# Small fp32 matmuls of a graph network's first row: 64-column weight tiles in pairs in place of 128-column ones

## The chip, the cores and the metric

The kernel runs on one core of one Trainium2 chip. A core has a matrix engine (PE in the profile, its weight loads listed as PEld), a vector engine (DVE), a scalar engine (ACT), a general engine (POOL), and a queue engine that issues DMAs (SP). The metric is the device time of one execution in microseconds.

## The reference

x is 8192 x 64, adj is a sparse 8192 x 8192 matrix of zeros and ones. The first layer, cut to what it computes:

```python
def lorentz_linear(x, W, b, scale):
    h = x @ W.T + b
    time = sigmoid(h[:, :1]) * exp(scale) + 1.1
    xn = h[:, 1:]
    sq = clip(sum(xn * xn, axis=-1, keepdims=True), 1e-08, None)
    s = (time * time - 1.0) / sq
    return concatenate([time, xn * sqrt(s)], axis=-1)

h = lorentz_linear(x, W, b, scale)
q = lorentz_linear(h, Wq, bq, scale_q)
k = lorentz_linear(h, Wk, bk, scale_k)
att = adj * sigmoid((2.0 + 2.0 * (qm @ k.T)) / att_scale + att_bias)   # qm: q with its first column negated
support = att @ h
x = layernorm(x + support / denorm)          # denorm from the squares of support's columns
```

The second layer is `relu([x, (adj @ x + x) / deg] @ W1 + b1)`, each row divided by its norm, added to x and normalised again.

## The kernel before

adj is cut into 16 x 16 squares of 512 x 512. There are 256 steps: step s takes square (s // 16, (s // 16 + s % 16) % 16). "Row 0" is the first 16 steps. In a step PE makes a 512 x 512 square of scores in four tiles of 128 x 512 (`score(s, t)`, lines 304 and 307, fp16), ACT puts the sigmoid over each tile (line 558), DVE multiplies it with adj (line 664, `product`), and one step later PE multiplies the result with h (`support`, line 358, fp32). From row 1 on PE also multiplies squares of adj with the first layer's output (`neighbours`, `again`, lines 370 and 384).

h, q and k are not there when row 0 begins: they are made beside it. The 8192 rows of x are taken in 8 chunks n of 1024 for h and in 16 pieces j of 512 for q and k:

- `linear_h(n)` (line 320) multiplies 8 tiles of x with W. ACT squares the result (line 567), DVE sums and inverts (`ratio_h`, lines 695 to 700), POOL takes the root (line 960), DVE scales into h (lines 707 and 709).
- `turn_h(n)` (line 327) turns a chunk of h, so that it can be the operand of the next matmuls; ACT copies it out (`rows_h`, line 573).
- `linear_qk(j)` (line 337) makes q and k of 512 rows; ACT, DVE and POOL scale them in the same way (lines 580 and 581, 719 to 725, 966, 735 to 738), ACT and POOL split them into two fp16 parts (lines 588 and 973).
- `turn_qk(j)` (line 348, fp16) turns the parts, and ACT copies them into the operands of the scores (lines 593 and 594).

No scheduler orders this: each engine runs the list that the code writes out, and waits on semaphores. On PE, step s of row 0 is

```python
for t in (0, 1): score(s, t)
...                                   # support(s - 1) here or behind the next two, by s
for t in (2, 3): score(s, t)
if s + 2 < NB: turn_qk(s + 2)
if s + 5 < NB: linear_qk(s + 5)
if s % 2 == 0 and s // 2 + 3 < NCH: turn_h(s // 2 + 3)
if s % 2 == 0 and s // 2 + 4 < NCH: linear_h(s // 2 + 4)
```

(NB is 16, NCH is 8, CH is 8, T is 4, D is 64, P is 128.) So the even steps 0 to 8 turn a chunk of h, and linear_h(4) to linear_h(7) stand in the steps 0, 2, 4 and 6. Before row 0 stand linear_h(0) to (3), turn_h(0) to (2), linear_qk(0) to (4) and turn_qk(0) and (1).

The first ten steps of row 0 use two banks of PSUM for the scores (`FOUR = 10`), so that score(s, 2) waits for the product of score(s, 0); the later ones use four. Both kernels have this.

In the profile one fp32 matmul of the code is two LDWEIGHTS and two MATMUL records, an fp16 one or a transpose is one of each. A shape like 65*128 is the rows and columns of the weight tile; a tile of 64 columns writes 64 of the 128 partitions of PSUM, and the kernel issues such tiles in pairs, one for each half (o = 0 and o = D). The scores, support, and three small fp32 jobs of the later rows already have this form: `fold_support` (line 394, 8 matmuls of 128*64 tiles over 64 columns), `turn_x1` (line 402, 4 matmuls of 128*64 tiles against the identity, over 128 columns) and `self_linear` (line 409, 4 of the same size).

Of the kernel before, what the change touches and what calls it, by code (L numbers as in the profile page):

```python
# [11 lines left out]
P = 128  # L12
N = 8192
D = 64
# [6 lines left out]
CH = 8  # L21
# [13 lines left out]
def row_of(s):  # L35
    return s // NB
# [53 lines left out]
def two_layers(nc, adj_sq, x_nat, x_t, w_t, wqk_t, w1_rows, scalars, out):  # L90
    ctx = ExitStack()
    with ctx:
        def sb(name, shape, dt=F32):
            return ctx.enter_context(nc.sbuf_tensor(name, shape, dt))
# [4 lines left out]
        def pb(name, shape, dt=F32):  # L99
            return ctx.enter_context(nc.psum_tensor(name, shape, dt))  # L100
# [5 lines left out]
        h = sb("h", [P, NT, D])  # L106
        x1 = sb("one_and_x1", [P, NT * (D + 1)])
        nb_t = sb("neighbour_t", [P, NB, S])
        ident = sb("ident", [P, P])
# [11 lines left out]
        bank = [pb(f"bank{i}", [P, 512]) for i in range(8)]  # L121
# [47 lines left out]
        xt = nb_t[0:D + 1, :, :].rearrange("p b i -> p (b i)")  # L169
        w_sb = w_lin[0:D + 1, 0:D]  # L170
        wqk_sb = w_lin[0:D + 1, D:3 * D]
        ht = x1[0:D + 1, 0:CH * P]
# [12 lines left out]
        h_bank = [bank[i] for i in (5, 2, 0, 2, 5, 2, 5, 2)]  # L185
# [104 lines left out]
        def _(pe):  # L290
# [20 lines left out]
            def linear_h(n):  # L311
                if n == 1:
                    pe.wait_ge(m["x_next"], 16)
                if n == 2:
                    pe.wait_ge(m["x_loaded"], 16)
                if h_before[n] is not None:
                    pe.wait_ge(m["h_rows_ready"], h_before[n] + 1)
                for t in range(CH):
                    c = (n * CH + t) * P
                    mm = pe.matmul(h_bank[n][:, t * D:(t + 1) * D], xt[:, c:c + P], w_sb, start=True, stop=True)  # L320
                mm.then_inc(m["lin_h_ready"], 1)

            def turn_h(n):
                pe.wait_ge(m["h_ready"], n + 1)
                for i in range(CH // 2):
                    t = n * CH + 2 * i
                    mm = pe.transpose(h_bank[n][:, i * P:(i + 1) * P],
                                      h[:, t:t + 2, :].rearrange("p t d -> p (t d)"), ident[:, :])
                mm.then_inc(m["h_t_ready"], 1)

            def linear_qk(j):
                pe.wait_ge(m["h_rows_ready"], j // 2 + 1)
                if j >= 2:
                    pe.wait_ge(m["qk_ready"], j - 1)
                for t in range(T):
                    c = (j % 2 * T + t) * P
                    mm = pe.matmul(bank[6 + j % 2][:, t * P:(t + 1) * P], ht[:, c:c + P], wqk_sb,  # L337
                                   start=True, stop=True)
                mm.then_inc(m["lin_qk_ready"], 1)

            def turn_qk(j):
# [85 lines left out]
            pe.wait_ge(m["loaded"], 16 * 4)  # L427
            pe.wait_ge(m["ones_ready"], 5)
            linear_h(0)
            linear_h(1)  # L430
            turn_h(0)
            linear_qk(0)
            linear_qk(1)
            turn_h(1)
            linear_h(2)
            linear_qk(2)
            turn_qk(0)
            linear_qk(3)
            turn_qk(1)
            turn_h(2)  # L440
            linear_h(3)
            linear_qk(4)
# [28 lines left out]
            for s in range(NB, STEPS):  # L471
# [6 lines left out]
                i, k = row_of(s) - 1, s % NB  # L478
# [592 lines left out]
```

## Time and profile before

| | us |
|---|---|
| median of 3 runs | 1476.32 |
| the three runs | 1476.32, 1472.75, 1476.32 |
| time of the profiled execution | 1476.38 |
| its span, first to last instruction | 1474.6 |
| PE busy in the span | 1426.0 |
| DVE busy | 887.3 |
| ACT busy | 843.8 |

The profiled execution takes 1.8 us more than its span. PE is busy in 97% of the span; what is not busy lies mostly in the first 140 us. The granted clock that the profile lists for PE has two levels, 1.00 and 0.50, which are 2.4 and 1.2 GHz. It lists no change ahead of 52.7 us and prints 1.00 there; the durations of the matmuls in that stretch are those of the lower level.

### The profile page before, as it was taken

How to read it: one execution, taken by the hardware profiler on the slowest of the kernel's cores; microseconds unless marked ns; L12 is line 12 of the kernel's file. 1: busy time of each engine (PE TensorE's matmuls, PEld its weight loads, DVE VectorE, ACT ScalarE, POOL GpSimd, SP SyncE). 2: the span in 40 equal slices, each digit the busy share in tenths (PEclk: the TensorE clock that was granted, in tenths of full speed). 3: DMA queues.
4: the chain of work that ended last, by engine and by line, in shares of the span. 5: the costliest groups of instructions: out<-in, count | busy, mean ns of one | idle time of the engine just before them, and what ended most of it. 6: DMA issues, size and time to landing. Idle time of an engine off the chain costs nothing.

```text
span 1474.6 us, 24435 instructions
## 1 busy us (share of the span) xinstructions
PE 1426.0 (97%) x9376; PEld 609.2 (41%) x9376; DVE 887.3 (60%) x1647; ACT 843.8 (57%) x1538; POOL 295.6 (20%) x648
## 2 busy tenths in 40 slices
PE   7988999999999999999999999999999999999993
PEld 6544444444444444444343444333333333334341
DVE  5678777676665656555564655545554554545577
ACT  3667877766675656555554545444444443445367
POOL 4343303213030303020020302003011030030057
PEclk9989999999999999999999999999999999999997
DMA  9334789779786968686776878678787777877793
GB/s 314 130 141 167 268 297 332 274 274 329 274 341 236 365 243 356 248 339 258 315 288 264 357 268 348 258 272 326 297 328 282 293 293 281 311 298 288 273 421 123
DMA packets 61851, 419.21 MB, mean 284 GB/s; under 512 B 7074, under 2 KB 11363, under 8 KB 11493
## 3 DMA queue, kind: packets, MB, share of 16 engines
q1 hardware_dynamic: 61734, 417.64, 74.2%
q8 instruction: 74, 1.21, 0.3%
q14 instruction: 43, 0.35, 0.1%
HBM read 415.52 MB, written 2.10 MB: 283 GB/s over the span
## 4 chain that ended last, share of the span: by engine, by line
PE 87%; issue 5%; DVE 3%; POOL 2%; ACT 1%; DMA 0%; POOLq 0%; SPq 0%; DVEq 0%; ACTq 0%
PE bank L358 29%; PE bank L304 14%; PE bank L307 14%; PE bank L370 14%; PE bank L384 14%; POOL one_and_x L973 1%; DVE h L807 1%; POOL degree L960 1%; PE bank L394 1%; DVE neighbour_t L747 0%; POOL relu_sums L966 0%; PE bank L409 0%; PE bank L402 0%; DVE q_row_swapped L816 0%; DVE x_of_row L817 0%
## 5 line engine op out<-in xcount | busy, mean ns | idle before, releaser
L558 ACT ACTIVATE bank<-bank,score_constants 128x512 f32<-128x512 f32 x1024 | 707.1, 749 | 537.4 <-PE bank L307 536.9
L664 DVE TENSOR_TENSOR product<-bank,adjacency_ring 128x512 f32<-128x512 f32 x1024 | 664.2, 689 | 280.0 <-ACT bank L558 279.0
L358 PE MATMUL bank<-product,h 128*64 128x512 f32 x2048 | 484.1, 594 | 0.0
L304 PE MATMUL bank<-q_stack,k_stack 128*64 128x512 f16 x2048 | 395.2, 383 | 3.1 <-DVE product L664 3.0
L307 PE MATMUL bank<-q_row_swapped,k_stack 128*64 128x512 f16 x2048 | 394.4, 382 | 0.0
L384 PE MATMUL bank<-adjacency_ring,one_and_x 128*64 128x512 f32 x1088 | 254.3, 592 | 0.1
L747 DVE TENSOR_TENSOR neighbour_t<-bank,neighbour_t 128x512 f32<-128x512 f32 x129 | 88.9, 691 | 260.0 <-PE bank L384 260.0
L370 PE MATMUL bank<-adjacency_ring,one_and_x 128*64 128x512 f32 x960 | 226.0, 592 | 0.0
L358 PEld LDWEIGHTS bank<-product,h 128*64 128x64 f32 x2048 | 144.2, 138 | 195.3 <-issue 150.3
L917 POOL TENSOR_TENSOR work_a<-support_nat 128x256 f32<-128x256 f32 x15 | 9.2, 612 | 914.3 <-ACT support_nat L517 914.3
L304 PEld LDWEIGHTS bank<-q_stack,k_stack 128*64 128x64 f16 x2048 | 116.6, 110 | 151.3 <-issue 60.2
L307 PEld LDWEIGHTS bank<-q_row_swapped,k_stack 128*64 128x64 f16 x2048 | 116.8, 111 | 140.4 <-issue 64.8
L384 PEld LDWEIGHTS bank<-adjacency_ring,one_and_x 128*64 128x64 f32 x1088 | 77.0, 137 | 146.6 <-issue 146.6
L370 PEld LDWEIGHTS bank<-adjacency_ring,one_and_x 128*64 128x64 f32 x960 | 67.4, 137 | 138.6 <-issue 138.6
L966 POOL TENSOR_TENSOR relu_sums<-relu_sums,plus_half 128x8 f32<-128x8 f32 x16 | 26.3, 1642 | 46.0 <-DVE relu_sums L725 46.0
L320 PE MATMUL bank<-w_folded,neighbour_t 65*128 65x64 f32 x128 | 24.9, 381 | 5.5 <-DMA w_folded<-wqk_t 5.5
L320 PEld LDWEIGHTS bank<-w_folded,neighbour_t 65*128 65x128 f32 x128 | 24.8, 297 | 5.5 <-DMA w_folded<-wqk_t 5.5
L337 PE MATMUL bank<-w_folded,one_and_x 65*128 65x128 f32 x128 | 23.4, 342 | 3.0 <-DVE one_and_x L738 1.7
L904 POOL TENSOR_TENSOR work_a<-work_a 128x128 f32<-128x128 f32 (+4 forms) x75 | 21.8, 291 | 11.0 <-issue 0.6
L904 POOL TENSOR_TENSOR work_b<-work_b 128x128 f32<-128x128 f32 (+4 forms) x75 | 21.7, 289 | 10.7 <-issue 0.2
L550 ACT ACTIVATE k_stack<-h,x_of_row 128x64 f32<-128x64 f32 x64 | 22.7, 426 | 1.7 <-POOL x_of_row L947 1.7
L337 PEld LDWEIGHTS bank<-w_folded,one_and_x 65*128 65x128 f32 x128 | 20.5, 245 | 4.5 <-issue 2.8
(131 smaller groups left out, 629.6 us busy)
## 6 DMA issues: line engine op xcount, KB each, us to landing
adjacency_ring<-adj_sq SPq DMA_DIRECT2D x392, 1024.0 KB, 6.9
x_of_row<-x_nat SPq DMA_DIRECT2D x16, 128.0 KB, 4.8
x<-product SPq DMA_DIRECT2D x16, 128.0 KB, 1.9
neighbour_t<-x_t SPq DMA_DIRECT2D x1, 1560.0 KB
neighbour_t<-x_t SPq DMA_DIRECT2D x2, 260.0 KB
w_rows_sb<-w_rows SPq DMA_DIRECT2D x1, 193.0 KB, 13.0
w_folded<-wqk_t SPq DMA_DIRECT2D x1, 32.5 KB
w_folded<-w_t SPq DMA_DIRECT2D x1, 16.2 KB
```

The costliest lines, as they stand in the source:

```text
L304: pe.matmul(to[o:o + D, :], kst[:, c + o:c + o + D], q1[:, i * S:(i + 1) * S], start=True, stop=False)
L307: mm = pe.matmul(to[o:o + D, :], kst[:, c + o:c + o + D], q2[:, i % 2, :], start=False, stop=True)
L320: mm = pe.matmul(h_bank[n][:, t * D:(t + 1) * D], xt[:, c:c + P], w_sb, start=True, stop=True)
L337: mm = pe.matmul(bank[6 + j % 2][:, t * P:(t + 1) * P], ht[:, c:c + P], wqk_sb, start=True, stop=True)
L358: mm = pe.matmul(acc_sup[o:o + D, :], h[:, j * T + t, :], prod[s % 2][:, t, :], start=k == 0 and t < 2, stop=k == NB - 1 and t >= 2)
L370: mm = pe.matmul(acc_nb[o:o + D, :], with_one(j * T + t), ring[:, n, t, :], start=j == 0 and t < 2, stop=j == i - 1 and t >= 2)
L384: mm = pe.matmul(again_acc(n)[o:o + D, :], with_one(j * T + t), ring[:, slot(place), t, :], start=at == SUMS[n][0] and t < 2, stop=at == S ...
L558: act.activation(of[:, :], of[:, :], ACT.Sigmoid, bias=cst[:, 6:7], scale=cst[:, 5:6]).then_inc(att_ready[t], 1)
L664: dve.tensor_tensor(prod[s % 2][:, t, :], score_bank(s, t)[:, :], ring[:, slot(n), t, :], ALU.mult)\
L747: dve.tensor_tensor(nb_t[:, i, :], again_acc(n)[:, :], nb_t[:, i, :], ALU.add)\
L904: then(pool.tensor_tensor(dst, buf[:, :, 0:w], buf[:, :, w:2 * w], ALU.add))
L966: pool.tensor_tensor(fqk[j % 2], vqk[j % 2], phalf[:, 0:2 * T].rearrange("p (t c) -> p t c", c=2), ALU.pow)\
```

## The change

`linear_h` and `linear_qk` cut each tile of 128 rows into two weight tiles of 64 columns, which write the lower and the upper half of the partitions: twice as many matmuls, each over as many columns as before. `turn_h`, which turned two tiles of 64 columns side by side with one transpose instruction, multiplies each tile on its own with the identity: 8 ordinary fp32 matmuls for a chunk in place of 4 transposes. `turn_qk` stays as it is. What stands where in PSUM, the waits and all other engines' lists are the same. "Four late score banks" in the change's name is the `FOUR = 10` that both kernels have.

```diff
             def linear_h(n):
 ...
                 for t in range(CH):
                     c = (n * CH + t) * P
-                    mm = pe.matmul(h_bank[n][:, t * D:(t + 1) * D], xt[:, c:c + P], w_sb, start=True, stop=True)
+                    for o in (0, D):
+                        mm = pe.matmul(h_bank[n][o:o + D, t * D:(t + 1) * D], xt[:, c + o:c + o + D], w_sb,
+                                       start=True, stop=True)
                 mm.then_inc(m["lin_h_ready"], 1)
 
             def turn_h(n):
                 pe.wait_ge(m["h_ready"], n + 1)
-                for i in range(CH // 2):
-                    t = n * CH + 2 * i
-                    mm = pe.transpose(h_bank[n][:, i * P:(i + 1) * P],
-                                      h[:, t:t + 2, :].rearrange("p t d -> p (t d)"), ident[:, :])
+                for i in range(CH):
+                    o = D * (i % 2)
+                    mm = pe.matmul(h_bank[n][o:o + D, i // 2 * P:(i // 2 + 1) * P], h[:, n * CH + i, :], ident[:, :],
+                                   start=True, stop=True)
                 mm.then_inc(m["h_t_ready"], 1)
 
             def linear_qk(j):
 ...
                 for t in range(T):
                     c = (j % 2 * T + t) * P
-                    mm = pe.matmul(bank[6 + j % 2][:, t * P:(t + 1) * P], ht[:, c:c + P], wqk_sb,
-                                   start=True, stop=True)
+                    for o in (0, D):
+                        mm = pe.matmul(bank[6 + j % 2][o:o + D, t * P:(t + 1) * P], ht[:, c + o:c + o + D], wqk_sb,
+                                       start=True, stop=True)
                 mm.then_inc(m["lin_qk_ready"], 1)
```

On PE, at the end of step 0 of row 0, this stands before the change (turn_qk(2), linear_qk(5), turn_h(3), linear_h(4), then the first scores of step 1; "128x64" is what a matmul writes, in partitions x columns, and x8 counts the matmuls of the code):

```order
L348 MATMUL bank<-ident,one_and_x 128x128 x8
L337 MATMUL bank<-w_folded,one_and_x 128x128 x4
L327 MATMUL bank<-ident,h 128x128 x4
L320 MATMUL bank<-w_folded,neighbour_t 128x64 x8
L304 MATMUL bank<-q_stack,k_stack 64x512 x2
```

and this with it, at the same place:

```order
L351 MATMUL bank<-ident,one_and_x 128x128 x8
L340 MATMUL bank<-w_folded,one_and_x 64x128 x8
L329 MATMUL bank<-ident,h 64x128 x8
L321 MATMUL bank<-w_folded,neighbour_t 64x64 x16
L304 MATMUL bank<-q_stack,k_stack 64x512 x2
```

Nothing changed places; the three middle entries have twice the matmuls, each half as wide in partitions. Lines behind 320 have moved down by two or three.

At the start of the program PE's list before the change is (linear_h(0) and (1), turn_h(0), linear_qk(0) and (1), turn_h(1), linear_h(2), linear_qk(2), turn_qk(0)):

```order
L320 MATMUL bank<-w_folded,neighbour_t 128x64 x16
L327 MATMUL bank<-ident,h 128x128 x4
L337 MATMUL bank<-w_folded,one_and_x 128x128 x8
L327 MATMUL bank<-ident,h 128x128 x4
L320 MATMUL bank<-w_folded,neighbour_t 128x64 x8
L337 MATMUL bank<-w_folded,one_and_x 128x128 x4
L348 MATMUL bank<-ident,one_and_x 128x128 x8
```

and with it:

```order
L321 MATMUL bank<-w_folded,neighbour_t 64x64 x32
L329 MATMUL bank<-ident,h 64x128 x8
L340 MATMUL bank<-w_folded,one_and_x 64x128 x16
L329 MATMUL bank<-ident,h 64x128 x8
L321 MATMUL bank<-w_folded,neighbour_t 64x64 x16
L340 MATMUL bank<-w_folded,one_and_x 64x128 x8
L351 MATMUL bank<-ident,one_and_x 128x128 x8
```

Here too only the number and the width of the matmuls differ. The lists of DVE, ACT and POOL have as many entries as before, in the same order.

## Rows read from the trace of the kernel before

**Rows 1.** The page, busy time of the engines (share of the span), instructions.

```profile
PE 1426.0 (97%) x9376; PEld 609.2 (41%) x9376; DVE 887.3 (60%) x1647; ACT 843.8 (57%) x1538; POOL 295.6 (20%) x648
```

**Rows 2.** Stretches: length, busy time of each engine, granted clock, DMA.

```profile
93.70:103.90 10.20, 10.20 (x42) 6.41 (x42) 5.80 (x19) 4.46 (x10) 2.75 (x2) 0.50 0.32 104
...
141.50:1455.60 1314.10, 1307.34 (x8638) 532.03 (x8634) 775.29 (x1311) 743.63 (x1308) 224.15 (x577) 1.00 0.78 299
```

**Rows 3.** Timeline, PE, end of step 0: start, lasting, instruction, records.

```profile
44.24 2.02 PE L337 MATMUL bank<-w_folded,one_and_x 65*128 65x128 f32 x8
46.05 1.06 PE L327 MATMUL bank<-ident,h 128*128 128x128 f32 x4
46.90 3.52 PE L320 MATMUL bank<-w_folded,neighbour_t 65*128 65x64 f32 x16
50.35 0.64 PE L304 MATMUL bank<-q_stack,k_stack 128*64 128x512 f16 x2
```

**Rows 4.** Timeline, PE, end of step 4; in brackets idle time before and releaser.

```profile
76.97 0.61 PE L348 MATMUL bank<-ident,one_and_x 128*128 128x128 f16 x8 [1.02 <-issue]
77.83 1.13 PE L337 MATMUL bank<-w_folded,one_and_x 65*128 65x128 f32 x8 [0.26 <-DVE one_and_x L738]
78.80 0.60 PE L327 MATMUL bank<-ident,h 128*128 128x128 f32 x4
79.24 1.90 PE L320 MATMUL bank<-w_folded,neighbour_t 65*128 65x64 f32 x16
81.07 0.41 PE L304 MATMUL bank<-q_stack,k_stack 128*64 128x512 f16 x2
```

**Rows 5.** Timeline, PE, row 1: fold_support and turn_x1, each with what follows.

```profile
158.04 0.63 PE L394 MATMUL bank<-fold,support_t 128*64 128x64 f32 x16
...
158.50 0.38 PE L304 MATMUL bank<-q_stack,k_stack 128*64 128x512 f16 x2
...
186.05 0.60 PE L402 MATMUL bank<-ident,one_and_x 128*64 128x128 f32 x8
...
186.49 0.38 PE L304 MATMUL bank<-q_stack,k_stack 128*64 128x512 f16 x2
```

**Rows 6.** Timeline, PE: turn_qk of step 5 and what follows it.

```profile
84.63 0.62 PE L348 MATMUL bank<-ident,one_and_x 128*128 128x128 f16 x8
85.09 1.11 PE L337 MATMUL bank<-w_folded,one_and_x 65*128 65x128 f32 x8
```

**Rows 7.** Timeline, all engines: who waited behind PE, and PE behind DVE.

```profile
52.31 1.48 DVE L664 TENSOR_TENSOR product<-bank,adjacency_ring 128x512 f32<-128x512 f32 x2 [5.63 <-ACT bank L558]
...
81.73 1.42 ACT L558 ACTIVATE bank<-bank,score_constants 128x512 f32<-128x512 f32 x2 [1.10 <-PE bank L307]
...
82.61 1.29 DVE L664 TENSOR_TENSOR product<-bank,adjacency_ring 128x512 f32<-128x512 f32 x2 [1.40 <-ACT bank L558]
...
87.04 0.41 PE L304 MATMUL bank<-q_stack,k_stack 128*64 128x512 f16 x2 [0.84 <-DVE product L664]
```

**Rows 8.** Timeline, the program's start: DVE, then PE ahead of row 0.

```profile
8.84 0.23 DVE L688 TENSOR_SCALAR relu_sums<-relu_sums,exp_scales 128x4 f32<-128x4 f32 x1
...
9.97 0.23 DVE L695 TENSOR_SCALAR degree<-degree,exp_scales 128x8 f32<-128x8 f32 x1 [0.90 <-ACT one_and_x L567]
...
32.68 1.12 PE L327 MATMUL bank<-ident,h 128*128 128x128 f32 x4
33.59 3.51 PE L320 MATMUL bank<-w_folded,neighbour_t 65*128 65x64 f32 x16
36.90 2.02 PE L337 MATMUL bank<-w_folded,one_and_x 65*128 65x128 f32 x8
38.85 0.64 PE L304 MATMUL bank<-q_stack,k_stack 128*64 128x512 f16 x2
```

**Rows 9.** Timeline, PE: turn_qk in the steps 6 and 8.

```profile
92.09 0.61 PE L348 MATMUL bank<-ident,one_and_x 128*128 128x128 f16 x8 [1.02 <-issue]
...
111.16 0.61 PE L348 MATMUL bank<-ident,one_and_x 128*128 128x128 f16 x8 [1.02 <-issue]
```

## Prediction

> **What bounds the kernel now.** I read the page first: PE is busy in 97% of the span [rows 1]. Then the table of stretches: from 141.5 to 1455.6 us PE is busy for 1307 of 1314 us [rows 2]. The change doesn't touch a matmul of that stretch, so whatever row 0 gains or loses arrives at the end unshortened. All the rest is in the first 143 us, and there I read the timeline engine by engine.
>
> The end of step 0 is one unbroken block of PE: linear_qk(5) from 44.24, turn_h(3) from 46.05, linear_h(4) from 46.90, and the first scores of step 1 at 50.35 [rows 3]. Everyone stands behind it: DVE had been idle for 5.63 us when its product began at 52.31 [rows 7]. The same block of step 4 runs from 77.83 to 81.07 [rows 4]. Its jobs last 0.97, 0.44 and 1.83 us against 1.81, 0.85 and 3.45 in step 0: half, so step 0 ran at 1.2 GHz and step 4 at 2.4. Behind this block too comes a chain: ACT waits 1.10 us for PE's scores (81.73), DVE waits 1.40 for ACT (82.61), and when DVE has worked off its list, PE waits 0.84 for DVE (87.04) [rows 7]. So in a warm even step PE's block is one link of a ring that closes over ACT, DVE and POOL, and a shorter block shortens the ring.
>
> The clock is the second thing. Between 93.7 and 103.9 us the granted clock is 0.50 [rows 2]. Before it fell PE had stood idle for 1.02 us and then run turn_qk (92.09). From that turn_qk to the one two steps on it is 19.07 us (92.09 to 111.16), from the one before (76.97) it is 15.12 [rows 4, 9]: the low clock costs 3.95 us. The three timed runs lie 3.57 us apart, about that price, so I take it that some executions have this low stretch and some not. The profiled one has it.
>
> **The change part by part.** The small jobs of row 1 already have the new form, and give the prices. fold_support, 8 matmuls of 64-column tiles over 64 columns (16 records), takes 158.50 - 158.04 = 0.46 us to the next matmul. turn_x1, 4 over 128 columns (8 records), takes 186.49 - 186.05 = 0.44 [rows 5]. Both at 2.4 GHz; at 1.2 I double them, as the old jobs doubled.
>
> - linear_h: now 16 matmuls over 64 columns, 2 x 0.46 = 0.92 in place of 1.83 (cold 1.84 in place of 3.45).
> - turn_h: now 8 over 128, 2 x 0.44 = 0.88 in place of 0.44 (cold 1.76 in place of 0.85). It gets slower: a one-pass transpose becomes two fp32 passes.
> - linear_qk: also 8 over 128, 0.88 in place of 0.97 (cold 1.76 in place of 1.81).
>
> Warm, the block of an even step comes to 2.68 in place of 3.24: -0.56. Cold it is 5.36 in place of 6.11: -0.75. The changes between 128- and 64-column tiles are as many in row 0 as before, since turn_qk keeps the wide form: one into it and one out of it in each step. I cost them at nothing.
>
> The sum, in order of time:
>
> 1. *Start.* linear_h(0) ends 1.7 us sooner, but DVE's constants run until 8.84 + 0.23 = 9.07, and its first work on h began at 9.97 [rows 8]: at most 0.9 is gained. turn_h(0), which follows on the same chain, gives 0.91 back. Net nothing. What comes then until turn_qk(1) waits on DVE and POOL, and I cost it at nothing.
> 2. *Ahead of row 0.* turn_h(2), linear_h(3) and linear_qk(4) fill 32.68 to 38.85, 6.17 us [rows 8]; new 1.76 + 1.84 + 1.76 = 5.36, and I take 0.75 as in step 0.
> 3. *Step 0.* Again -0.75. Together 1.5 us at the low clock. But if the clock rises at 52.7 whatever PE has done by then, part of the time gained is spent on support(0) at 1.2 GHz. Following scores(1) through ACT and DVE, whose own work does shift by the whole, I keep 1.1 of the 1.5.
> 4. *Steps 2, 4 and 6.* 3 x -0.56 = -1.68, at the warm price for all three. ACT's copy of the turned h begins later, as turn_h ends later; by my count it is still over just before the next scores are there, so it stays covered, with little to spare.
> 5. *Step 8.* turn_h(7) and no linear_h: +0.44 - 0.09 = +0.35.
> 6. linear_qk in odd steps, -0.09 each, lies beside DVE's chain: nothing.
>
> -1.1 - 1.68 + 0.35 = -2.4 us. Against the profiled execution (1476.38, with the median at 1476.32) that is 1474.0 with a low stretch of the same price, and 1470.0 without it.
>
> **Which of the two.** Where the clock falls depends on how little PE does around the idle spot behind the scores of an even step. The old step follows 1.02 us of idling with turn_qk, linear_qk, the transposes of turn_h, and linear_h, whose 16 records take 114 ns each for 64 columns. The new one follows it with 2.68 us in which, at the pace of rows 5, matmul follows matmul. I hold that the low stretch is more likely gone than kept; and since everything before it moves by 2 us, it would not fall in the same place in any case. That leans on no more than one fall and its surroundings. The Trainium skill (TensorE: Matmul & The Clock Gate, section on PE-mode transpose) says that transposes don't count as PE being busy for the clock; turn_h would then begin to count. No row here shows that by itself. It points the same way.
>
> **The rivals.**
>
> *Kept* (0.30): a low stretch of about the same cost stays, 1474.0. For it: the idle 1.02 us and turn_qk are untouched, and two of the three timed runs seem to have it.
>
> *Early* (0.10): the denser work ahead of row 0 lifts the clock before scores(0) and not at 52.7. Then the first scores gain 0.85, the block up to step 1 half of its new 6.2, scores(1) 0.4, in all 4.3 us, which DVE's 5.63 idle us [rows 7] have room for. With the low stretch gone: 1466. Against it: the scores at 38.85 did not lift it before.
>
> *Short instructions* (0.10): the new block of an even step is 64 matmul records with 64 weight loads, 128 instructions; before it was 56. Rows 5 show only bursts of 32 and 16 behind long matmuls, which may have been fetched in advance. The nearest long-lasting pace is turn_qk's, 16 instructions in 85.09 - 84.63 = 0.46 us, 29 ns each [rows 6]. At that, the block takes 3.68: +0.44 for each warm even step, +0.45 in step 8, and the cold gains stay, since 3.68 is under 5.36. -1.1 + 1.32 + 0.45 = +0.7, which is 1477 with the low stretch. The Trainium skill (same page, section Back-to-back issue gap) states a floor of about 25 ns from one short matmul to the next, and about 62 where the sequencer decodes them itself. By 62 the block's 64 matmul records would take 3.97 us, which is +0.73 a step and about 1478. The trace speaks against the 62: fold_support's 16 records go by in 0.46 us, 29 ns each.
>
> *Slower* (0.05): the two tiles of a pair don't run side by side when 65 rows hold weights, which is a form no row shows. At twice the price the block is 5.36 warm and 10.72 cold: 2 x 4.6 + 3 x 2.12 + 2.1 = +17.7, about 1494. It breaks even where a job costs 1.12 times its price in rows 5, and is slower by over 0.3% from 1.34 times on. Against it: the tiles of fold_support and turn_x1 differ from these in their rows alone.
>
> The remaining 0.05 is for what I don't see, such as two more low stretches at 3.95 each (1482).
>
> **How the numbers follow.** The likeliest (0.40) is the gain with the low stretch gone: 1470.0, by itself 1468.5 to 1471.9. The range takes in *kept* and *short instructions* above and most of the way to *early* below: 1465.5 to 1477; outside lie half of *early* and what is slower. 0.3% is 4.4 us, about what a measurement can tell, so faster means below 1471.9. That is nearly all of the likeliest (0.37), *early* (0.10) and a little of *kept* (0.03): 0.50. Slower is *slower* and most of the rest: 0.08. The same has 0.42.
>
> **What the profile after would show.** linear_h's jobs: 32 records, start to start 0.92 us warm and 1.84 cold; turn_h's 16 records 0.88; linear_qk's 16 records 0.88. At 1.8 or above for linear_h, *short instructions* or *slower* is right. The first scores of step 1 at about 48.9 in place of 50.35; turn_qk to turn_qk over two warm steps 14.56 in place of 15.12; DVE's start on h at 9.1 and not sooner. The table of stretches shows whether a stretch at 0.50 is left between 54 and 138 us, and whether the first scores at 38 us already run at 2.4 GHz. I am wrong if the even steps keep their 15.12 although the block is shorter (then ACT or POOL closes the ring), or if the clock's low stretches grow.

## The result, and the profile after

| | before | after |
|---|---|---|
| median, runs taken in turn on one chip | 1475.02 (8) | 1467.36 (8) |
| lowest and highest | 1471.39, 1477.71 | 1464.80, 1470.38 |
| profiled execution: time, span | 1476.38, 1474.6 | 1468.73, 1466.9 |

(One run of before, at 3432.83 us, was disturbed and is left out of its highest. The median of the other seven is 1473.72.) The ratio on record is 0.9948, with 0.9932 to 0.9965 as its interval: faster by 0.5%, beyond the 0.3% of the prediction. (By the median of the seven it is 0.9957, which is 6.4 us.) 1467.36 lies in the range of 1465.5 to 1477, 2.6 us below the forecast of 1470.0.

The page of after, first its span, then the busy time of the engines, to be held against [rows 1]:

```profile
span 1466.9 us, 25139 instructions
...
PE 1412.2 (96%) x9728; PEld 599.9 (41%) x9728; DVE 888.8 (61%) x1647; ACT 843.9 (58%) x1538; POOL 295.6 (20%) x648
```

PE has 352 matmul records more and is busy for 13.8 us less. DVE, ACT and POOL do what they did. The table of stretches (length, busy time of each engine, granted clock, DMA):

```profile
54.00:142.00 88.00, 73.16 (x730) 39.41 (x732) 76.30 (x193) 69.33 (x125) 39.11 (x30) 1.00 0.44 156
142.00:1448.00 1306.00, 1299.20 (x8576) 528.31 (x8572) 769.95 (x1304) 736.96 (x1298) 222.80 (x573) 1.00 0.78 299
```

The second stretch is as full as in [rows 2], so the end did follow row 0. The last 19 us behind it, in which PE does next to nothing, are as long as before (18.9 and 19.0). The first stretch is the surprise: the granted clock never leaves 1.00. The 10.2 us at 0.50 of [rows 2] are gone, and so is a second one of before that the prediction had not looked for:

```profile
138.10:141.50 3.40, 3.40 (x22) 1.70 (x22) 1.97 (x5) 2.57 (x5) 0.89 (x1) 0.50 0.18 29
```

The timeline of PE in after, from the jobs ahead of row 0 to the first scores of step 1; these answer to [rows 8] and [rows 3]:

```profile
33.08 1.97 PE L329 MATMUL bank<-ident,h 128*64 128x128 f32 x16
34.84 1.92 PE L321 MATMUL bank<-w_folded,neighbour_t 65*64 65x64 f32 x32
36.55 1.92 PE L340 MATMUL bank<-w_folded,one_and_x 65*64 65x128 f32 x16
38.25 0.64 PE L304 MATMUL bank<-q_stack,k_stack 128*64 128x512 f16 x2
...
43.78 1.98 PE L340 MATMUL bank<-w_folded,one_and_x 65*64 65x128 f32 x16
45.54 1.92 PE L329 MATMUL bank<-ident,h 128*64 128x128 f32 x16
47.25 1.69 PE L321 MATMUL bank<-w_folded,neighbour_t 65*64 65x64 f32 x32
48.77 0.39 PE L304 MATMUL bank<-q_stack,k_stack 128*64 128x512 f16 x2
```

Cold, turn_h takes 1.76 us start to start (33.08 to 34.84), linear_h 1.71, linear_qk 1.70: 5.17 in place of 6.17. In step 0 linear_h takes 1.52 and not 1.71, and the scores behind it last 0.39 us and not 0.64. So the clock rose while linear_h(4) ran, and scores(1), which were cold in [rows 3], are warm.

The end of step 4 and what follows, against [rows 4], and turn_qk of the steps 6 and 8, against [rows 9]:

```profile
74.74 0.61 PE L351 MATMUL bank<-ident,one_and_x 128*128 128x128 f16 x8 [1.02 <-issue]
75.61 1.09 PE L340 MATMUL bank<-w_folded,one_and_x 65*64 65x128 f32 x16 [0.26 <-DVE one_and_x L741]
76.50 1.07 PE L329 MATMUL bank<-ident,h 128*64 128x128 f32 x16
77.38 1.13 PE L321 MATMUL bank<-w_folded,neighbour_t 65*64 65x64 f32 x32
78.31 0.42 PE L304 MATMUL bank<-q_stack,k_stack 128*64 128x512 f16 x2
...
81.92 0.61 PE L351 MATMUL bank<-ident,one_and_x 128*128 128x128 f16 x8
...
84.81 0.41 PE L304 MATMUL bank<-q_stack,k_stack 128*64 128x512 f16 x2 [0.93 <-DVE product L667]
...
89.86 0.61 PE L351 MATMUL bank<-ident,one_and_x 128*128 128x128 f16 x8 [1.02 <-issue]
...
104.99 0.61 PE L351 MATMUL bank<-ident,one_and_x 128*128 128x128 f16 x8 [1.02 <-issue]
```

Warm, the jobs take 0.89, 0.88 and 0.93 us: the block is 2.70 in place of 3.24, as forecast (2.68). But from 74.74 to 89.86 it is 15.12 us, the same as before. From 89.86 to 104.99 it is 15.13 in place of 19.07.

Where the two profiled executions come apart, place by place. A minus sign means that after is earlier; "step" is what was added since the line above.

| place on PE | before | after | shift | step |
|---|---|---|---|---|
| first matmul | 5.48 | 5.97 | +0.49 | +0.49 |
| scores(0) | 38.85 | 38.25 | -0.60 | -1.09 |
| scores(1) | 50.35 | 48.77 | -1.58 | -0.98 |
| scores(2) | 56.80 | 54.57 | -2.23 | -0.65 |
| turn_qk of steps 2, 4, 6 | 61.85, 76.97, 92.09 | 59.62, 74.74, 89.86 | -2.23 each | 0 |
| turn_qk of step 8 | 111.16 | 104.99 | -6.17 | -3.94 |
| turn_qk of step 12 | 137.96 | 131.80 | -6.16 | 0 |
| behind the second low stretch | 143.69 | 136.04 | -7.65 | -1.49 |
| span | 1474.6 | 1466.9 | -7.7 | 0 |

Of the 7.7 us between these two executions, 2.7 were won up to step 2, on PE's cold jobs and by the earlier rise of the clock, 5.4 are low stretches that did not come, and 0.5 was lost at the start, where the weights landed later. No other part of the table moved. This splits two executions, not the medians. The mean granted clock is on record for every execution (it leaves out the time ahead of the first rise, so an early rise with a fall behind it, as in after_again below, lowers it): of the eight of after the profiled one has the highest, 0.994, and is the second slowest; the fastest two, at 1464.80 and 1465.02, have 0.988. Two executions of before, at 1471.41 and 1471.44, have 0.994 as well, which leaves room for no low stretch but the last 19 us, which have 0.50 in before and in after; against them the profiled execution of after is 2.7 us faster.

### The profile page after: what moved, and what is told of

It is laid out like the page before. It is cut to its first block, busy times and chain, and to the rows that moved or that the text cites. A ratio compares the mean times of both kernels' runs of the same rounds, so it can differ in the third digit from the quotient of the medians.

```text
span 1466.9 us, 25139 instructions
## 1 busy us (share of the span) xinstructions
PE 1412.2 (96%) x9728; PEld 599.9 (41%) x9728; DVE 888.8 (61%) x1647; ACT 843.9 (58%) x1538; POOL 295.6 (20%) x648
## 4 chain that ended last, share of the span: by engine, by line
PE 88%; issue 5%; DVE 4%; POOL 2%; ACT 1%; DMA 0%; POOLq 0%; SPq 0%; DVEq 0%; ACTq 0%
PE bank L361 29%; PE bank L304 14%; PE bank L307 14%; PE bank L373 14%; PE bank L387 14%; POOL one_and_x L976 1%; DVE h L810 1%; POOL degree L963 1%; PE bank L397 1%; DVE neighbour_t L750 0%; POOL relu_sums L969 0%; PE bank L405 0%; PE bank L412 0%; DVE q_row_swapped L819 0%; DVE x_of_row L820 0%
## 5 line engine op out<-in xcount | busy, mean ns | idle before, releaser
L340 PE MATMUL bank<-w_folded,one_and_x 65*64 65x128 f32 x256 | 22.5, 332 | 4.6 <-DVE one_and_x L741 3.3
L538 ACT ACTIVATE h<-h 128x64 f32<-128x64 f32 x64 | 15.5, 243 | 10.8 <-DVE h L810 10.7
L351 PE MATMUL bank<-ident,one_and_x 128*128 128x128 f16 x128 | 11.0, 235 | 10.9 <-issue 8.8
L340 PEld LDWEIGHTS bank<-w_folded,one_and_x 65*64 65x64 f32 x256 | 18.4, 170 | 6.9 <-issue 5.1
```

What stands on the lines that cost most here:

```text
L340: mm = pe.matmul(bank[6 + j % 2][o:o + D, t * P:(t + 1) * P], ht[:, c + o:c + o + D], wqk_sb, start=True, stop=True)
```

## Why the even steps kept their 15.12 us

The prediction named this as what would prove it wrong, "then ACT or POOL closes the ring". The trace shows how. POOL and DVE behind step 4's block, first in before:

```profile
81.29 1.64 POOL L966 TENSOR_TENSOR relu_sums<-relu_sums,plus_half 128x8 f32<-128x8 f32 x1 [4.42 <-DVE relu_sums L725]
...
82.89 1.16 POOL L973 TENSOR_TENSOR one_and_x<-one_and_x 128x512 f16<-128x512 f32 x1
...
83.82 0.26 DVE L735 TENSOR_TENSOR relu_sums<-relu_sums 128x8 f32<-128x8 f32 x1
...
84.11 0.68 DVE L736 TENSOR_TENSOR one_and_x<-bank,relu_sums 128x504 f32<-128x504 f32 x1
```

and in after, where the lines have moved by three:

```profile
79.06 1.64 POOL L969 TENSOR_TENSOR relu_sums<-relu_sums,plus_half 128x8 f32<-128x8 f32 x1 [4.42 <-DVE relu_sums L728]
...
80.66 1.16 POOL L976 TENSOR_TENSOR one_and_x<-one_and_x 128x512 f16<-128x512 f32 x1
...
81.07 0.78 DVE L738 TENSOR_TENSOR relu_sums<-relu_sums 128x8 f32<-128x8 f32 x1
...
81.88 0.68 DVE L739 TENSOR_TENSOR one_and_x<-bank,relu_sums 128x504 f32<-128x504 f32 x1
```

POOL's root (L966) and then its low half (L973) follow DVE's sums. Both are earlier by 2.23, the shift that step 4 already had when it began. DVE's small product of two SBUF tiles (L735) does come 2.75 us earlier, since PE, ACT and `product` ahead of it gained 0.5. But it then lasts 0.78 us in place of 0.26, and ends at 81.85, 0.03 behind the end of POOL's instruction (81.82); before, it ended at 84.08, also 0.03 behind (84.05). DVE's next instruction stands at 84.11 and 81.88: 2.23 again. So POOL's low half holds DVE, and the half microsecond is given back within one instruction, on an engine that no list of idle time names, because DVE counts as busy.

Left alone by POOL the same instruction takes 0.17 us (in low_early_before, below). So in before it would have ended at 83.99, 0.09 us ahead of where POOL let it end: the chain over PE's block was just shorter than the chain over POOL.

The Trainium skill (SBUF — State Buffer, section SBUF: two separate sides) says that a DVE operation with two SBUF inputs and a GpSimd operation that reads SBUF take a shared pair of ports exclusively, and that the later one fully blocks. The trace agrees: 0.26 and 0.78 us for the same instruction, with its end 0.03 us behind POOL's in both.

## The experiments

Twelve runs, four on each of three chips; before ran beside them on each, with medians of 1473.91, 1473.66 and 1473.73. The theories, as the expectations call on them: that the gain is linear_h's alone; that turn_h as ordinary matmuls keeps the clock up; that low stretches are what makes the times scatter; that POOL and DVE close the ring.

| kernel | median | ratio (95%) | first matmul to scores(0) | two even steps | stretches at 0.50 in row 0, up to 142 us |
|---|---|---|---|---|---|
| before | 1473.7 to 1473.9 | | 33.37 | 15.12 | 93.7–103.9, 138.1–141.5 |
| after | 1467.36 | 0.9948 | 32.28 | 15.12 | none |
| h_pairs | 1467.52 | 0.9952 (0.9935, 0.9970) | 31.30 | 15.12 | 128.3–131.7 |
| turn_mm | 1479.06 | 1.0034 (1.0018, 1.0049) | 36.30 | 15.81 | 100.2–110.5, 134.4–137.8 |
| qk_pairs | 1472.89 | 0.9992 (0.9972, 1.0011) | 33.22 | 15.14 | 80.4–90.7 |
| fill_before | 1471.25 | 0.9966 (0.9951, 0.9980) | 33.37 | 15.12 | none |
| low_early_before | 1469.35 | 0.9959 (0.9944, 0.9974) | 33.36 | 14.57 | none |
| low_early_after | 1465.10 | 0.9940 (0.9917, 0.9964) | 31.29 | 14.58 | 127.3–130.7 |
| h_qk_pairs | 1468.15 | 0.9959 (0.9944, 0.9975) | 30.90 | 15.13; 15.33 with a low stretch | 65.8–69.2 |
| spin_after | 1466.24 | 0.9940 (0.9918, 0.9962) | 30.39 | 15.13 | 128.1–131.5 |
| h_early | 1473.94 | 1.0003 (0.9991, 1.0016) | 31.27 | 15.12; 19.06 with a low stretch | 61.5–71.7, 95.6–105.9, 140.0–143.4 |
| h_late | 1470.18 | 0.9968 (0.9957, 0.9979) | 33.36 | 15.11 | 131.0–134.4 |
| after_again | 1466.25 | 0.9950 (0.9934, 0.9966) | 32.27 | 15.11 | none |
| low_early_spin | 1462.62 | 0.9921 (0.9904, 0.9938) | 29.10 | 14.56 | 128.4–131.8 |

The last three columns are each of one profiled execution. In spin_after, low_early_spin and after_again the clock also rose and fell again ahead of the stretches listed (low at 22.3–42.8, at 22.6–29.4 and 39.7–46.5, and at 26.0–49.9). The ratios are those on record; they differ from the ratios of the medians by up to 0.16% (fill_before: 0.9966, by its medians 0.9982), since the times of a kernel stand in clusters and a median falls into one of them. Differences in us are those of medians.

**One hunk of the change at a time: h_pairs, turn_mm, qk_pairs.** The kernel before, with linear_h's hunk alone, turn_h's alone, linear_qk's alone.

```diff
# h_pairs
-                    mm = pe.matmul(h_bank[n][:, t * D:(t + 1) * D], xt[:, c:c + P], w_sb, start=True, stop=True)
+                    for o in (0, D):
+                        mm = pe.matmul(h_bank[n][o:o + D, t * D:(t + 1) * D], xt[:, c + o:c + o + D], w_sb,
+                                       start=True, stop=True)
# turn_mm
-                for i in range(CH // 2):
-                    t = n * CH + 2 * i
-                    mm = pe.transpose(h_bank[n][:, i * P:(i + 1) * P],
-                                      h[:, t:t + 2, :].rearrange("p t d -> p (t d)"), ident[:, :])
+                for i in range(CH):
+                    o = D * (i % 2)
+                    mm = pe.matmul(h_bank[n][o:o + D, i // 2 * P:(i // 2 + 1) * P], h[:, n * CH + i, :], ident[:, :],
+                                   start=True, stop=True)
# qk_pairs
-                    mm = pe.matmul(bank[6 + j % 2][:, t * P:(t + 1) * P], ht[:, c:c + P], wqk_sb,
-                                   start=True, stop=True)
+                    for o in (0, D):
+                        mm = pe.matmul(bank[6 + j % 2][o:o + D, t * P:(t + 1) * P], ht[:, c + o:c + o + D], wqk_sb,
+                                       start=True, stop=True)
```

Expected of h_pairs: 

> Only linear_h in pairs; turn_h and linear_qk as before. Clock theory (the shorter jobs gain only ahead of step 2, where PE is at 1.2 GHz and everyone waits for it; in the warm even steps the ring closes over POOL and they gain nothing; the rest of the gain is that the clock doesn't fall between 54 and 142 us, and that comes mostly from turn_h as ordinary matmuls): about -1.6 ahead of row 0 and -1.6 in step 0, turn_qk to turn_qk over two warm steps still 15.12 us, low stretches as often as before: about 3 us less than before. Work theory (PE's block is part of the ring in every even step): 0.9 us less in each of the steps 2, 4 and 6 as well, 14.2 in place of 15.12, about 6 us less in all.

Expected of turn_mm: 

> Only turn_h as ordinary matmuls of 64-column tiles. Work theory: 0.9 us more ahead of row 0 and in step 0, 0.44 more in each later even step, about 3.5 us slower than before. Clock theory: the same 1.8 us lost in the cold part, but no stretch at 0.50 between 54 and 142 us, which gives back 4 to 5.4 us against an execution of before that has them; the two-step distance stays 15.12: 1 to 3 us faster than before.

Expected of qk_pairs: 

> Only linear_qk in pairs: its jobs go from 0.97 to 0.90 us warm. Both theories: within 1 us of before, low stretches as often as before.

linear_h alone is as good as the whole change (1467.52 and 1467.36). The time, 6.4 us below before, is that of the work theory, and the 15.12 us of two even steps are that of the clock theory, so neither held whole; in its profile the clock rose at 43.0 us, and one short low stretch came. linear_qk alone is nothing that can be told. turn_h alone is slower than before, by 5 us. Its end of step 4, on PE, in turn_mm:

```profile
83.56 1.13 PE L337 MATMUL bank<-w_folded,one_and_x 65*128 65x128 f32 x8 [0.26 <-DVE one_and_x L738]
84.62 1.09 PE L327 MATMUL bank<-ident,h 128*64 128x128 f32 x16
85.65 2.00 PE L320 MATMUL bank<-w_folded,neighbour_t 65*128 65x64 f32 x16
87.57 0.41 PE L304 MATMUL bank<-q_stack,k_stack 128*64 128x512 f16 x2
```

The block is 4.01 us (83.56 to 87.57). By the single prices it would be 3.24 + 0.44 = 3.68; but here a change of tile width stands before and behind turn_h, and the three jobs take 1.06, 1.03 and 1.92 us in place of 0.97, 0.88 and 1.83, 0.33 us for the two changes. That is 0.77 more than before, and the two steps take 0.69 more (15.81). So the ring is one-sided: a block that grows by 0.77 lengthens it by nearly all of that, one that shrinks by 0.54 doesn't shorten it. The block of before stood just at the edge, by the 0.09 us worked out above: 0.77 - 0.09 = 0.68 us should show, and 0.69 do. Ahead of row 0 the same form costs 2.9 us (36.30 against 33.37), and the theory that it keeps the clock up by itself falls with this row of turn_mm's table of stretches:

```profile
100.20:110.50 10.30, 10.30 (x51) 6.82 (x51) 4.73 (x16) 4.37 (x10) 2.75 (x2) 0.50 0.29 102
```

**What the low stretches cost: fill_before.** Before, with extra score-like matmuls where PE waits ahead of turn_qk. They write the bank of turn_qk, which overwrites them.

```diff
+                    pe.wait_ge(m["stacks_a"], s + 2)
+                    for _ in range({2: 4, 4: 4, 6: 4, 8: 4, 9: 2, 10: 4, 11: 4, 12: 8}.get(s, 0)):
+                        for o in (0, D):
+                            pe.matmul(bank[3][o:o + D, :], kst[:, o:o + D], q1[:, 0:S], start=True, stop=True)
```

Expected: 

> The kernel before, with extra score-like matmuls into the bank of turn_qk, whose result is overwritten: 8 of 512 columns (0.86 us warm) in each idle spot ahead of turn_qk in the steps 2, 4, 6, 8, 10 and 11, 4 in step 9, 16 in step 12. Clock theory: no stretch at 0.50 between 54 and 142 us, about 4 to 5.4 us less than an execution of before that has them, so a median some 3 to 4 us lower and a smaller spread. Work theory: the same time or up to 1 us more.

Step 4 in it, on PE: the filling, then turn_qk after 0.16 us of idling in place of 1.02.

```profile
76.39 1.03 PE L467 MATMUL bank<-q_stack,k_stack 128*64 128x512 f16 x8
...
77.58 0.61 PE L348 MATMUL bank<-ident,one_and_x 128*128 128x128 f16 x8 [0.16 <-issue]
```

Its table of stretches shows no 0.50 behind the first rise:

```profile
56.00:142.00 86.00, 80.08 (x626) 42.85 (x626) 72.85 (x191) 68.34 (x125) 39.28 (x30) 1.00 0.41 149
```

More work and 2.7 us less time, at the same 15.12 us for two even steps. Its twelve runs lie between 1467.7 and 1472.1, where 29 of before lie between 1471.7 and 1481.9: the upper end comes down by far the most. The mean granted clock of all twelve is 0.992 or 0.993, that of the 29 of before 0.984 to 0.991: so the low stretches of row 0 are a cost of several microseconds that differs from execution to execution, and filling PE's idle spots kept them away. They are not all of the scatter: at the same mean clock the twelve still stand in two groups, four at 1467.7 to 1468.3 and eight at 1471.0 to 1472.1. I had expected 3 to 4 us.

**The ring on POOL: low_early_before, low_early_after.** POOL makes the low half one step sooner, while it would otherwise wait 4.42 us for DVE's sums, and no longer behind the root. Once on the kernel before, once on the changed one.

```diff
+            low(2)
...
-                if s + 2 < NB:
-                    low(s + 2)
+                if s + 3 < NB:                 # between factor_h and factor_qk(s + 4)
+                    low(s + 3)
```

Expected on before: 

> The kernel before, POOL's list changed: low(s + 3) stands ahead of factor_qk(s + 4), so that POOL subtracts the next piece's low part while it would stand idle, not behind the root. POOL theory (the ring of the even steps closes over DVE's sums, POOL's root and then POOL's low, and turn_qk waits for the last): no 1.02 us idle ahead of turn_qk in even steps, two steps under 14.6 us in place of 15.12, 2 to 5 us faster. Rival (DVE's own list closes the ring): the idle spot goes but the distance stays within 0.2 us of 15.12, and the time too.

Expected on after: 

> The same edit on the changed kernel. POOL theory: with POOL out of the way PE's block is back in the ring, so that two steps are also 0.3 to 0.6 us shorter than with the same edit on the kernel before; 3 to 6 us less than the changed kernel. Rival: two steps as long as there, and the time of the changed kernel within 1 us.

turn_qk of the steps 4 and 6, first in low_early_before, then in low_early_after:

```profile
77.59 0.62 PE L348 MATMUL bank<-ident,one_and_x 128*128 128x128 f16 x8
...
92.17 0.62 PE L348 MATMUL bank<-ident,one_and_x 128*128 128x128 f16 x8
```

```profile
69.45 0.62 PE L351 MATMUL bank<-ident,one_and_x 128*128 128x128 f16 x8
...
84.03 0.62 PE L351 MATMUL bank<-ident,one_and_x 128*128 128x128 f16 x8
```

14.58 in both. The ring did close over POOL's low half, and moving it takes 0.54 off two steps and 4.3 us off the kernel before. Three such pairs of steps make 1.6 of these. (The steps 8 to 12 take 24.71 us in place of 26.80, but the next one takes 6.43, where fill_before, without a low stretch too, has 4.24, so nothing is left of that.) The rest is, as its profile has it, that no low stretch came. But I had expected that PE's shorter block would then pay on the changed kernel, and it doesn't: the two are alike to 0.01. The traces show what closes the new ring, in low_early_after:

```profile
74.83 1.64 POOL L969 TENSOR_TENSOR relu_sums<-relu_sums,plus_half 128x8 f32<-128x8 f32 x1 [1.70 <-DVE relu_sums L728]
...
76.50 0.17 DVE L738 TENSOR_TENSOR relu_sums<-relu_sums 128x8 f32<-128x8 f32 x1 [0.50 <-POOL relu_sums L969]
```

Between 69.35 and 83.94 us DVE waits only for POOL's root, 0.5 us each time, and never for PE or ACT; the root waits for DVE's sums. So the ring runs over DVE's list and POOL's root, and PE's block is no link of it. In low_early_before DVE waits once for ACT as well (0.50 us, until 83.39), while the root (82.97 to 84.61) lasts as long, and its step is 7.14 us against 7.15. On the changed kernel the edit brings 2.3 us against the first runs of after and 1.2 against after_again, less than on before, and its interval overlaps theirs.

**The change without turn_h's part: h_qk_pairs.** The changed kernel, with turn_h as transposes again.

```diff
-                for i in range(CH):
-                    o = D * (i % 2)
-                    mm = pe.matmul(h_bank[n][o:o + D, i // 2 * P:(i // 2 + 1) * P], h[:, n * CH + i, :], ident[:, :],
-                                   start=True, stop=True)
+                for i in range(CH // 2):
+                    t = n * CH + 2 * i
+                    mm = pe.transpose(h_bank[n][:, i * P:(i + 1) * P],
+                                      h[:, t:t + 2, :].rearrange("p t d -> p (t d)"), ident[:, :])
```

Expected: 

> The changed kernel with turn_h as transposes again. Theory of linear_h (all of the gain is linear_h's shorter cold jobs and the earlier rise of the clock behind them): 1 to 2 us faster than the changed kernel, or the same. Theory of turn_h (ordinary matmuls in turn_h keep the clock up): low stretches come back and it is 2 to 4 us slower than the changed kernel.

scores(0) come 1.38 us sooner than in after, but the median is the same within what can be told (1468.15 against 1467.36 and 1466.25). With transposes it has one low stretch of 3.4 us and none of 10:

```profile
65.80:69.20 3.40, 3.40 (x14) 1.53 (x12) 3.02 (x10) 2.09 (x4) 2.14 (x2) 0.50 0.50 193
```

So turn_h as matmuls doesn't keep the clock up alone (turn_mm), and the transposes don't bring back a long low stretch where linear_h is dense. What turn_h's part is worth beside linear_h's lies within 2 us of nothing.

**Warming up ahead of row 0: spin_after.** The changed kernel with 22 pairs of matmuls of the identity into a bank that nothing uses yet.

```diff
+            def spin(pairs):
+                for _ in range(pairs):
+                    for o in (0, D):
+                        pe.matmul(bank[4][o:o + D, 0:P], ident[:, o:o + D], ident[:, :], start=True, stop=True)
+
+            pe.wait_ge(m["ones_ready"], 5)
+            spin(4)
             pe.wait_ge(m["loaded"], 16 * 4)
-            pe.wait_ge(m["ones_ready"], 5)
...           # spin(9) behind linear_h(1), spin(3) behind turn_h(0), spin(2) behind linear_h(2), spin(4) ahead of turn_qk(1)
```

Expected: 

> The changed kernel with extra matmuls of the identity into the still unused bank of support, in PE's idle spots ahead of row 0: 8 ahead of linear_h(0), 18 ahead of turn_h(0), 6 ahead of linear_qk(0), 4 ahead of linear_qk(2), 8 ahead of turn_qk(1). Clock theory: the clock rises by about 15 us and stays up; the cold jobs on the path halve, scores(0) starts 2 to 4 us sooner, the block of step 0 takes 2.7 us in place of 5, and the kernel is 3 to 7 us faster than the changed one. Rival (the cold part waits on DVE and POOL anyway, or the extra matmuls delay the jobs behind them): the same time or up to 3 us slower.

Its stretches: the clock does rise 36 us sooner, and falls back after 10.2.

```profile
12.10:22.30 10.20, 6.56 (x126) 5.80 (x124) 6.55 (x26) 3.58 (x8) 4.01 (x4) 1.00 0.99 337
22.30:42.80 20.50, 18.69 (x164) 14.53 (x166) 14.94 (x50) 12.13 (x26) 11.14 (x8) 0.50 0.90 373
```

scores(0) come 1.9 us sooner than in after, the end 1.1 at best: a little, and not told apart from nothing by this run alone. The 3 to 7 us that I expected needed a clock that stays up.

**Only half of linear_h: h_early, h_late.** Before, with linear_h(0) to (3), all ahead of row 0, in pairs; and with (4) to (7), those in the steps 0, 2, 4 and 6.

```diff
-                    for o in (0, D):
-                    mm = pe.matmul(h_bank[n][:, t * D:(t + 1) * D], xt[:, c:c + P], w_sb, start=True, stop=True)
+                    for o in (0, D) if n < 4 else (0,):       # h_late: n >= 4
+                        d = D if n < 4 else P                 # h_late: n >= 4
+                        mm = pe.matmul(h_bank[n][o:o + d, t * D:(t + 1) * D], xt[:, c + o:c + o + d], w_sb,
+                                       start=True, stop=True)
```

Expected of h_early: 

> The kernel before with only linear_h(0) to (3), those ahead of row 0, in pairs. Cold theory (the gain is the cold jobs on the path and the clock's earlier rise behind them): scores(0) starts about 31.3 us after the first matmul in place of 33.4, the clock rises some us sooner than 52.8 us, and with linear_h(4) as before a low stretch can last 10 us again: 2 to 4 us faster than before, wide spread. Late theory (the gain sits in row 0): within 1 us of before.

Expected of h_late: 

> Only linear_h(4) to (7), those in the steps 0, 2, 4 and 6, in pairs. Cold theory: the cold one in step 0 gives 1.6 us, the three warm ones nothing (two steps stay 15.12 us), and a stretch at the low clock ends after some 3 us and not after 10, since linear_h is dense when it runs in one: 2 to 4 us faster than before, and no executions above 1477. Late theory: all of the gain, 6 us.

h_early has its 2.1 us at scores(0), and loses them all: its profile shows three low stretches, two of them long,

```profile
61.50:71.70 10.20, 10.20 (x44) 6.35 (x44) 5.79 (x20) 4.41 (x10) 2.75 (x2) 0.50 0.28 104
...
95.60:105.90 10.30, 10.30 (x44) 6.46 (x45) 5.85 (x20) 4.49 (x10) 2.75 (x2) 0.50 0.28 102
```

and that missed what I expected. h_late wins nothing ahead of row 0 and nothing in its warm steps (15.11), yet is 3.5 us faster, with one short stretch:

```profile
131.00:134.40 3.40, 3.40 (x19) 1.51 (x20) 2.29 (x6) 3.33 (x6) 1.16 (x1) 0.50 0.25 58
```

That the long stretches stay away in h_late doesn't rest on one profile: eleven of its twelve executions have a mean granted clock of 0.991 to 0.993 and one has 0.990, where those of h_early have 0.985 to 0.991 and those of before beside them 0.986 to 0.991. Its clock rose early as well, at 45.7 us, but not because of the pairs. Up to linear_h(4) PE's list in h_late is that of before, and the clock had risen inside linear_qk(5) ahead of it, which takes 1.55 us to turn_h and not 1.81:

```profile
44.40 1.72 PE L340 MATMUL bank<-w_folded,one_and_x 65*128 65x128 f32 x8
...
46.48 1.15 PE L322 MATMUL bank<-w_folded,neighbour_t 65*64 65x64 f32 x32
```

So the first rise falls differently in executions that PE runs alike up to there (45.7 us here, 52.8 in before, 54.5 in fill_before). The halves bring 0 and 3.5 us, the whole 6.4. The linear_h of row 0 pays through its own job in step 0, 0.9 us warm to about 1.7 cold, and through the low stretches, of which none is long any more. That what is won ahead of row 0 is kept once those are short would explain why the whole is more than the halves; no run isolates it.

**After again, and the best version: after_again, low_early_spin.** The changed kernel unchanged, and the changed kernel with both gaining edits (POOL's low half sooner, and the spinning).

Expected of after_again: 

> The changed kernel once more, beside its parts: 1467 us, two steps of row 0 15.12 us as in the first profile; the clock's rise and its low stretches need not fall in the same places.

Expected of low_early_spin: 

> The changed kernel with both edits that gained: low ahead of the root on POOL, and the extra matmuls ahead of row 0. If they add up: two steps 14.58 us, scores(0) about 30.4 us after the first ordinary matmul, 1463 to 1465 us. If the earlier clock is lost again in PE's idle spots behind it: that of low_early_after, 1465 us.

On another chip after gives 1466.25 and 0.9950: the result stands. Its profile again has no 0.50 once row 0 is warm:

```profile
49.90:142.00 92.10, 77.32 (x771) 41.45 (x768) 79.41 (x203) 73.45 (x134) 39.22 (x30) 1.00 0.42 149
```

low_early_spin is at 1462.62, 3.6 us below after_again on the same chip, and 0.79% below before: the two edits add, to about the sum of what each showed by itself (2.3 and 1.1 against the first runs of after). In its profile the clock was up for the second time from 29.4 to 39.7 us, and scores(0) came 29.10 us after the first ordinary matmul, sooner than the 30.4 expected.

## Why the prediction was right, and where not

The direction and the size class came true, and so did the likeliest case ("the gain with the low stretch gone") in both profiles of after. But the sum came out near by luck, since two of its terms were off in opposite directions. Step by step:

1. *Start, nothing.* Right. DVE's first work on h stands right behind its last constant (9.59 behind 9.33 + 0.23). The 0.49 us by which the first matmul came later belongs to the weights' transfer.
2. *Ahead of row 0, -0.75.* Right in kind, measured -1.09 (1.00 in the three jobs, 0.09 ahead of them). The cold prices were 1.76, 1.71 and 1.70 in place of 1.76, 1.84 and 1.76: doubling the warm price overstated two jobs.
3. *Step 0, 1.1 kept of 1.5 in steps 2 and 3 together.* Mis-sized: 2.72 were kept (1.09 + 0.98 + 0.65). The clock did not rise "at 52.7 whatever PE has done by then". It rose at 48.5, inside linear_h(4), so scores(1) were warm. That is half of the rival *early*: it named an earlier rise, but before scores(0), and those stayed cold (0.64 us). In low_early_after, whose list on PE is that of after, it came whole: the clock rose at 35.2 us and scores(0) were warm (at 36.71, 0.39 us). In the single profiles the clock of every kernel with linear_h(4) to (7) in pairs rises for row 0 between 35 and 50 us, that of every other between 51 and 59. That is a leaning and not a shown effect of the pairs, since in h_late the rise came ahead of the first of them; how much of the 2.72 us is the jobs and how much is where the rise happened to fall stays open.
4. *Steps 2, 4 and 6, -1.68.* Failed. The block is shorter by 0.54, as computed, and nothing of it arrives. The step took "one link of a ring" to mean that the ring follows this link. A ring over DVE's list and POOL's root and low half was longer by 0.09 us; 1.40 us of DVE waiting for ACT in [rows 7] is only idle time, and the wait that then decides is inside a DVE instruction. I costed ACT's cover in this step and never POOL's. low_early_before, which moves the low half, has 14.58 us in place of 15.12.
5. *Step 8, +0.35.* Did not show (7.27 and 7.28 to step 9).
6. *Odd steps, nothing.* Right.

The two misses of terms offset each other, which is luck: -1.1 became -2.7, and -1.33 from steps 4 and 5 became 0. Then the clock: 3.95 us for the stretch in steps 6 and 8, measured 3.94; the second one, 1.49, was in the trace and I did not look for it. Against the profiled execution of after (1468.73) the forecast is 1.3 us too high: -1.6 from steps 2 and 3, +1.3 from steps 4 and 5, -1.5 for the second stretch and +0.5 for the late start. The other 1.4 us to the median is how that one execution stands to its seven sisters.

Of the reason for *gone* the runs bear out a half. Where linear_h is dense in row 0 (h_pairs, h_late, h_qk_pairs), no profile has a stretch longer than 3.4 us once row 0 is warm; where it is as in before, four kernels of six have one of 10.2 or 10.3 (before, turn_mm, qk_pairs, h_early), and the two without (fill_before, low_early_before) had the idle spot filled or the steps shortened. *Kept* thus has no long stretch for it in any profile with the change; a short one came in six of the eight that have the pairs in row 0. The part about turn_h is not borne out. The Trainium skill's rule that transposes don't count as PE being busy (TensorE: Matmul & The Clock Gate, section on PE-mode transpose) may hold or not; that leaving them out keeps the clock up, as I had drawn from it, turn_mm and h_qk_pairs speak against. What stays open is why a given stretch falls where it does: after had none in two profiles, h_pairs a short one, and I can say which kernels are prone to it, not when. And the worth of turn_h's and linear_qk's parts beside linear_h's is below what 6 to 12 runs can tell.

*Short instructions* is refuted by the jobs' own durations: linear_h's 32 records take 0.93 us, 29 ns each, and all the block's 64 take 2.70 and not 3.68. *Slower* too: at twice the price the block would take 5.36.

## What to carry to other kernels

Before you cost a shorter link of a ring, list every engine's chain through the same step and look for one that is just as long; an instruction that lasts longer than its siblings, and ends with another engine's, is a wait that no idle column shows. Look also at what the clock does behind a saving: h_early's 2.1 us were lost to low stretches later on, and with PE's idle spots filled (fill_before) none came. One profile doesn't tell where the clock rises and falls in the other executions. And try a change's hunks one by one: here one of three carried it, and one alone would have been a loss.

## What the runs showed of the hardware

- A DVE product of 128x8 took 0.26 us in before and 0.78 in after, and ended 0.03 us behind POOL's instruction in both; in low_early_before, with POOL idle, it took 0.17.
- The low stretches of row 0, once it is warm, lasted 3.4 or 10.2 to 10.3 us and nothing between, in fourteen profiles. In before a long one cost 3.95 us, a short one 1.49.
- Going from tiles of 128 columns to tiles of 64 and back cost 0.33 us in turn_mm at 2.4 GHz, an estimate from the three jobs' 4.01 us against 3.68 by their single prices.
- A clock brought up early is not kept: with the spinning it rose at 12.1 us and fell at 22.3. Without it, in after_again, it rose at 22.6 and fell at 26.0.
- The clock rose for row 0 at 45.7 us in h_late and at 54.5 in fill_before, whose lists on PE are the same up to 45.7.
